# Two attention layers with depthwise convolutions: taps loaded whole, and one image's group norm and tokens moved ahead of the other's last projection

### Which function is being tuned?

```python
x = x + _L0_conv_ref(_gn(x), ...)       # qkv with low-rank parts, attention, projection
x = x + _L1_conv_ref(_gn(x), ...)
# inside _L1_conv_ref
qkv = x @ w_qkv.T + b_qkv               # then split by heads into q, k, v
q = layer_norm(dwconv3x3(q, w_pool_q), g_q, b_q)
k = layer_norm(dwconv3x3(k, w_pool_k), g_k, b_k)
v = layer_norm(dwconv3x3(v, w_pool_v), g_v, b_v)
attn = softmax(q * scale @ k.T + rel_h + rel_w)
o = attn @ v + q
return o @ w_proj.T + b_proj
# _gn: group norm over 32 groups, mean and variance over one image
```

### What does the change do?

The banded matrix conv_w is built on the host's side of the layout and comes from memory in three transfers, one for each of q, k and v; conv_rows, its clearing, its seven transfers and the three copies go. In layer 0's last steps the mean of image 0 stands ahead of the projections (1, 1) and (1, 2), its variance ahead of (1, 2), and the q and k tokens of image 0 are made there too, in bank b. The group norm of image 0 is applied ahead of image 1's residual. Behind, image 1's q and k tokens, convolutions 0 and 1, and both images' v tokens follow each other; VectorE sums and centres k's convolution earlier; and the numbers of idle matmuls of layer 1 are others.

```diff
...
         ("max", 0): 6,
-        ("mean", 1): 3, ("var", 1): 1, ("xn", 1): 2, ("conv", 0): 4, ("conv", 1): 4, ("conv", 2): 5, ("ln", 0): 1, ("ln", 1): 4, ("rel", 1, 0): 1, ("rel", 1, 1): 0,
+        ("mean", 1): 5, ("var", 1): 4, ("xn", 1): 8, ("conv", 0): 4, ("conv", 1): 4, ("conv", 2): 5, ("ln", 0): 1, ("ln", 1): 4, ("rel", 1, 0): 1, ("rel", 1, 1): 0,
         ("aug", 1): 0, ("max", 1): 6}
...
                   fill[2], ("scoresT", *divmod(2 * part + 3, PAIRS)), fill[3]]
-    steps += [("values", 1, 1), ("project", 1, 0), ("values", 1, 2), ("project", 1, 1)]
-    steps += [("mean", 0, 0), ("project", 1, 2), ("var", 0, 0)] if layer == 0 else [("project", 1, 2)]
+    steps += [("values", 1, 1), ("project", 1, 0), ("values", 1, 2)]
+    steps += [("mean", 0, 0), ("project", 1, 1), ("var", 0, 0), ("early", 0, 0), ("early", 0, 1), ("project", 1, 2)
+              ] if layer == 0 else [("project", 1, 1), ("project", 1, 2)]
     return [step for step in steps if step]
...
 USES_A += [("v", i) for i in range(G)] + attention_uses_a(0)
-USES_A += [("qkv", t, i) for t in range(2) for i in range(G)]
+USES_A += [("qkv", t, 1) for t in range(2)]
 USES_A += [("ln", t, i) for t in range(2) for i in range(G)]
...
 USES_B = [("rel", 0, 0), ("rel", 0, 1)] + attention_uses_b(0)
-USES_B += [("conv", 0), ("conv", 1), ("rel", 1, 0), ("rel", 1, 1)] + attention_uses_b(1)
+USES_B += [("early", t) for t in range(2)] + [("conv", 0), ("conv", 1), ("rel", 1, 0), ("rel", 1, 1)] + attention_uses_b(1)
 NUM_A = {use: n for n, use in enumerate(USES_A)}
...
         rel_w = sb("rel_w", [CK, 4, NF, HC])
-        conv_rows = sb("conv_rows", [HALO, HALF, TR])
         conv_w = sb("conv_w", [HALO, TR, HALF])
...
         out_w_loaded, conv_loaded, y_stored = sem("out_w_loaded"), sem("conv_loaded"), sem("y_stored")
-        conv_w_ready, conv_cleared, borders_set, idle_set, rows_padded, probs_padded, ones_set = sem("conv_w_ready"), sem("conv_cleared"), sem("borders_set"), sem("idle_set"), sem("rows_padded"), sem("probs_padded"), sem("ones_set")
+        borders_set, idle_set, rows_padded, probs_padded, ones_set = sem("borders_set"), sem("idle_set"), sem("rows_padded"), sem("probs_padded"), sem("ones_set")
+        conv_w_loaded = [sem(f"conv_w_loaded{t}") for t in range(3)]
         lora_made, w_ready, rel_w_ready = sem("lora_made"), sem("w_ready"), sem("rel_w_ready")
...
-        conv_loads += [(conv_rows[mh * W:(mh + 3) * W, mh * W:(mh + 1) * W], a["conv_block"]) for mh in range(ROWS)]
-
         @block.sync
...
-            sp.wait_ge(conv_cleared, 1)
             for dst, src in conv_loads:
                 sp.dma_start(dst, src).then_inc(conv_loaded, 16)
+            for t in range(3):
+                rows = slice(t * HD, (t + 1) * HD)
+                sp.dma_start(conv_w[:, rows], a["conv_w"][:, rows]).then_inc(conv_w_loaded[t], 16)
             sp.wait_ge(q_high_ready, 4)
...
                 cols = slice(2 * i0, 2 * (i0 + n))
-                keep_warm(bank_b[0][:, 0], WARM["mean", layer])
+                keep_warm(bank_b[0][:, layer], WARM["mean", layer])
                 pe.wait_ge(stats_ready, G * layer + i0 + n)
...
                 dst = gn_tile(layer, i0, n, 1)[0]
-                keep_warm(bank_b[0][:, 0], WARM["var", layer])
+                keep_warm(bank_b[0][:, layer], WARM["var", layer])
                 if i0:
...
                     pe.wait_ge(rstd_ready, layer * i0 + 1)
+                elif layer:
+                    pe.wait_ge(attn_taken, G * QUADS)
                 mm(dst, gmean, mv[:, 1, cols], start=True, stop=False)
...
                         (project_attn if layer else project0)(i, n)
+                    elif product == "early":
+                        tokens_qkv(n, 0)
                     elif product == "mean":
...
             def tokens_qkv(t, i):
-                use = ("qkv", t, i)
                 if t == 2:
...
                     pe.wait_ge(biases_taken, 1)
+                elif i == 0:
+                    dst = tile_b(("early", t))[:, 0]
+                    b_wait_free(pe, ("early", t))
                 else:
-                    dst = tile_a(use)
-                    a_wait_free(pe, use)
+                    dst = tile_a(("qkv", t, i))
+                    a_wait_free(pe, ("qkv", t, i))
                 if t == 0:
-                    keep_warm(dst, WARM["xn", 1])
+                    keep_warm(dst, WARM["xn", i])
                     pe.wait_ge(xn_ready, G + i + 1)
...
                                  w_qkv1[0:rows, k, t * C:(t + 1) * C], start=(k == 0), stop=(k == 1))
-                ins.then_inc(v_tokens_full if t == 2 else a_full_of(use), 1)
+                ins.then_inc(v_tokens_full if t == 2 else b_full_of(("early", t)) if i == 0 else a_full_of(("qkv", t, i)), 1)
...
                     pe.wait_ge(v_tokens_taken, G)
-                pe.wait_ge(conv_w_ready, t + 1)
+                pe.wait_ge(conv_w_loaded[t], 16)
                 if t < 2:
-                    for i in range(G):
-                        a_wait_done(pe, ("qkv", t, i))
+                    b_wait_done(pe, ("early", t))
+                    a_wait_done(pe, ("qkv", t, 1))
                 for b, n in np.ndindex(2, HD // 2):
...
             group_norm_var(1, 1, 1)
-            tokens_qkv(0, 0)
             tokens_qkv(0, 1)
+            tokens_qkv(1, 1)
             convolve(0)
-            tokens_qkv(1, 0)
-            tokens_qkv(1, 1)
             convolve(1)
+            tokens_qkv(2, 0)
+            tokens_qkv(2, 1)
             channels(0)
-            tokens_qkv(2, 0)
             relative(1, 0)
...
             channels(1)
-            tokens_qkv(2, 1)
             convolve(2)
...
                     normalise(layer, 1, 2)
+                    group_norm_apply(1, 0, 1)
                     for c in range(2):
...
                     statistics(1, 1)
-                    group_norm_apply(1, 0, 1)
                 else:
...
             variance(0)
+            channel_sums(1)
             scale(0)
-            channel_sums(1)
+            centre(1)
             channels_q()
-            centre(1)
             variance(1)
...
             def take_qkv(t, i):
-                use = ("qkv", t, i)
                 if t == 2:
                     act.wait_ge(v_tokens_full, i + 1)
+                    src, done = bank_c[:, i], v_tokens_taken
+                elif i == 0:
+                    b_wait_full(act, ("early", t))
+                    src, done = tile_b(("early", t))[:, 0], b_done_of(("early", t))
                 else:
-                    a_wait_full(act, use)
-                src = bank_c[:, i] if t == 2 else tile_a(use)
+                    a_wait_full(act, ("qkv", t, i))
+                    src, done = tile_a(("qkv", t, i)), a_done_of(("qkv", t, i))
                 s.activation(conv_in[:, :, t * HD:(t + 1) * HD, i, :],
                              src[0:HALO, 0:2 * C].rearrange("p (z r h) -> p z r h", z=2, h=NH), ACT.Copy
-                             ).then_inc(v_tokens_taken if t == 2 else a_done_of(use), 1)
+                             ).then_inc(done, 1)
...
             attention(0)
+            take_qkv(0, 0)
+            take_qkv(1, 0)
             group_norm_rstd(1, 1, 1)
-            take_qkv(0, 0)
             take_qkv(0, 1)
-            take_qkv(1, 0)
+            take_qkv(1, 1)
             square(0)
-            take_qkv(1, 1)
             ln_rstds(0)
...
             relative(1, 1)
-            take_qkv(2, 0)
+            for i in range(G):
+                take_qkv(2, i)
             for i in range(G):
...
                 s.activation(high[:, 1, i].bitcast(F32R), full[0:CK, 1, i], ACT.Copy).then_inc(k_high_ready, 1)
-            take_qkv(2, 1)
             square(2)
...
                         v.tensor_tensor(attn[:, i, q, 0:T], attn[:, i, q, 0:T], sums[:, q, 0:T], ALU.mult).then_inc(attn_ready, 1)
-
-            def conv_taps(t):
-                rows = slice(t * HD, (t + 1) * HD)
-                v.tensor_copy(conv_w[:, rows].rearrange("p m t -> p t m"), conv_rows[:, :, rows]).then_inc(conv_w_ready, 1)
...
                                 ALU.subtract).then_inc(q_low_ready, 1)
-            v.memset(conv_rows[:], 0.0).then_inc(conv_cleared, 1)
-
-            pool.wait_ge(conv_loaded, 16 * len(conv_loads))
-            conv_taps(0)
             attention(0)
-            conv_taps(1)
-            conv_taps(2)
             for i in range(G):
...
             conv_block[i, mw + j - 1, mw] = taps[i, j]
+    conv_w = np.zeros((HALO, TR, HALF), np.float32)
+    for mh in range(ROWS):
+        conv_w[mh * W:(mh + 3) * W, :, mh * W:(mh + 1) * W] = conv_block.reshape(3 * W, W, TR).transpose(0, 2, 1)
     arrays = {
...
         "b_o1": arr("L1_conv_b_proj"),
-        "conv_block": conv_block.reshape(3 * W, W, TR),
+        "conv_w": conv_w,
     }
...
```

### Where does the old version spend its time?

How to read it: one execution, slowest core, us unless ns; L and a number is a source line. 1 busy time by engine, 2 the same in 40 slices (tenths; PEclk the granted TensorE clock), 3 DMA queues, 4 the chain that set the end, 5 groups by cost and what they waited for, 6 DMA issues and landing times.

```text
span 130.5 us, 2400 instructions; the slowest of 8 cores (128.0 to 130.5 us)
## 1 busy us (share of the span) xinstructions
PE 111.3 (85%) x920; PEld 86.5 (66%) x920; DVE 78.1 (60%) x192; ACT 57.3 (44%) x97; POOL 35.9 (28%) x38
## 2 busy tenths in 40 slices
PE   6998999549899989847479999999967899999960
PEld 2563489446867768435268979886955777788740
DVE  5965356317576984646960458799158576982251
ACT  0609775301558785401021050775031768755620
POOL 8960494000006423109900000600015600221110
PEclk9999999965579999999999999999999689999998
DMA  3890055575980000000000000037566100000011
GB/s 89 186 252 9 0 164 153 178 216 158 204 190 5 0 0 5 3 0 0 0 0 0 5 0 0 12 81 214 167 199 186 46 0 8 0 5 0 0 45 47
DMA packets 7022, 9.22 MB, mean 71 GB/s; under 512 B 903, under 2 KB 6265, under 8 KB 7012
## 3 DMA queue, kind: packets, MB, share of 16 engines
q1 hardware_dynamic: 7012, 9.08, 25.8%
HBM read 2.98 MB, written 0.30 MB: 25 GB/s over the span
## 4 chain that ended last, share of the span: by engine, by line
PE 51%; DVE 14%; SPq 11%; issue 11%; ACT 5%; DMA 4%; POOL 2%; DVEq 0%
SPq L377 10%; PE bank_a L502 7%; PE bank_b L457 6%; PE bank_b L535 5%; PE bank_b L686 4%; PE bank_b L526 4%; PE bank_a L561 4%; PE bank_a L665 4%; PE bank_c L553 4%; ACT probs L1079 3%; PE bank_b L490 3%; PE bank_a L584 3%; DMA q_aug<-rel 2%; DMA k_aug<-low 2%; POOL attn L1215 2%
## 5 line engine op out<-in xcount | busy, mean ns | idle before, releaser
L842 DVE TENSOR_REDUCE neg_max<-bank_a 98x2 f32<-98x392 f32 x40 | 21.0, 558 | 8.4 <-PE bank_a L502 7.8
L1079 ACT ACTIVATE probs<-bank_b 98x784 f32<-98x784 f32 x24 | 19.2, 823 | 11.2 <-PE bank_b L535 11.1
L502 PE MATMUL bank_a<-k_aug,q_aug 128*98 128x196 f32 x80 | 16.0, 310 | 0.2
L535 PE MATMUL bank_b<-q_aug,k_aug 128*98 128x196 f32 x96 | 14.5, 278 | 1.2 <-ACT q_aug L1057 1.1
L1215 POOL TENSOR_TENSOR attn<-attn,sums 128x196 f32<-128x196 f32 x11 | 6.6, 599 | 30.5 <-DVE sums L867 30.5
L1057 ACT ACTIVATE q_aug<-bank_b 4x784 fp32r<-4x784 f32 x12 | 9.7, 808 | 11.7 <-PE bank_b L526 11.7
L1219 POOL COPY conv_w<-conv_rows 126x1568 f32<-126x1568 f32 x3 | 9.2, 3118 | 19.3 <-DMA conv_rows<-in_conv_block 19.3
L502 PEld LDWEIGHTS bank_a<-k_aug,q_aug 128*98 128x98 f32 x80 | 11.6, 200 | 4.1 <-DVE neg_max L842 2.3
L457 PE MATMUL bank_b<-idle 128*128 128x512 bf16 (+1 forms) x47 | 12.9, 404 | 1.5 <-DVE idle L967 1.2
L535 PEld LDWEIGHTS bank_b<-q_aug,k_aug 128*98 128x98 f32 x96 | 11.7, 178 | 2.0 <-ACT q_aug L1057 2.0
L553 PE MATMUL bank_c<-probs,v_aug 128*32 128x196 f32 x192 | 11.3, 334 | 0.0
(11 more groups left out here) (116 smaller groups left out, 191.8 us busy)
## 6 DMA issues: line engine op xcount, KB each, us to landing
q_aug<-rel SPq DMA_DIRECT2D x16, 128.6 KB
q_aug<-high SPq DMA_DIRECT2D x8, 147.0 KB
k_aug<-high SPq DMA_DIRECT2D x8, 147.0 KB
conv_rows<-in_conv_block SPq DMA_DIRECT2D x7, 110.2 KB
q_aug<-low SPq DMA_DIRECT2D x4, 147.0 KB
k_aug<-low SPq DMA_DIRECT2D x4, 147.0 KB
w_o<-in_w_o SPq DMA_DIRECT2D x2, 288.0 KB
w_qkv<-in_w_qkv SPq DMA_DIRECT2D x1, 432.0 KB
```

Of the source, the lines that this page charges most:

```text
L502: ins = mm(tile_a(use)[0:HALF, z * T:(z + 1) * T], q_aug[:, n // 2, i, n % 2, z * HALF:(z + 1) * HALF], k_aug[:, n // 2, i, n % 2, :], sta ...
L535: ins = mm(tile_b(use)[0:HALF, m, z * T:(z + 1) * T], k_aug[:, p, i, m, z * HALF:(z + 1) * HALF], q_aug[:, p, i, m, :], start=True, stop=True)
L842: v.tensor_reduce(neg_max[:, i, n // 4, :, n % 4], tile_a(use)[0:HALF, 0:2 * T].rearrange("p (z t) -> p z t", z=2), AX_X, ALU.max, negate= ...
L1079: s.activation(probs[0:HALF, pair % PROBS].rearrange("p m z t -> p m (z t)"), tile_b(use)[0:HALF, :, 0:2 * T], ACT.Exp).then_inc(b_done_of ...
```

### How long did it take before?

| | |
|---|---|
| time, median of 2 | 133.41 us (133.34 to 133.49) |
| the profiled execution | 132.45 us, span of its slowest core 130.5 us |
| busy: PE, DVE, ACT, POOL | 85%, 60%, 44%, 28% |
| chain that ended last | PE 51%, DVE 14%, DMA queue of SyncE 11%, issue 11%, ACT 5% |
| POOL, clearing conv_rows | 4.02 us, from 16.89 us |
| POOL, the three copies into conv_w | 3.1 us each, at 40.3, 59.2 and 62.1 us |
| convolutions 0, 1 and 2 on TensorE | end at 73.4, 79.8 and 94.4 us |
| first scores of layer 1 | start at 97.57 us |

### What happened to the run time?

The kernel now needs 2.4% more time.

| | before | after |
|---|---|---|
| time, median | 133.34 us (10 runs) | 136.42 us (11 runs) |
| ratio, 95% interval | | 1.0235 (1.0193 to 1.0276) |
| the profiled execution, span of its slowest core | 132.45 us, 130.5 us | 135.21 us, 133.2 us |
| busy: PE, DVE, POOL | 111.3, 78.1, 35.9 us | 116.6, 74.8, 23.0 us |
| idle matmuls into bank b (L457 before, L458 after) | 47, 12.9 us | 63, 17.1 us |

The account below looks back on a forecast made before the run. One serial path, from image 1's last projection through q's chain to k_aug, was taken to bound the kernel. Attention of layer 1 starting 1.75 us later gave 135.2 us, plus 0.1 for the clock: 135.3, range 131.8 to 137.2.

Parts of the forecast that it names:

- the clock's term: Before layer 1's attention: TensorE may idle about 3 us instead of 1.2, the clock dips somewhat more afterwards; 0.1 us added.
- The stall: VectorE's two scalings of image 0 stretch to 4.09 us beside POOL's tap copies; the 3.2 us between them should vanish.
- The path: Serial path from image 1's last projection to k_aug, which layer 1's attention waits for: attention starts 1.75 us later.
- the projection's delay: Image 1's last projection, behind image 0's variance, 6 warm matmuls and two token products, ends near 63.0 instead of 60.2.
- the forecast's sum: From image 1's mean at 64.8, through output bias, warm matmuls, tokens and convolution 0, to channels_q at 83.8 against 82.05.
- The 8 idle matmuls ahead of image 1's tokens: Before image 1's tokens, 8 warm matmuls instead of 2 cover the scaling, counted on the path at 0.215 us each.
- a deep dip: Longer idle before layer 1's attention brings layer 0's dip, first steps 9.4 us against 8.15: 136.5 us; over 2% slower 0.30.

### Why was the prediction nearly right, and which term was wrong?

The prediction was 135.3 us, with 131.8 to 137.2 as its range; measured were 136.42 us against 133.34. The direction and most of the mechanism held; the size of the clock's term did not, and it is what lies between the forecast and the measured time.

- **The stall.** It was forecast that VectorE's scaling of image 0 is held 3.2 us by GpSimd's two tap copies, and that this goes with them. After the change the two scalings take 0.67 us instead of 4.09. With the whole taps alone, in the old order, the path to convolution 0 was 1.5 us shorter and the kernel took 131.48 us; with the copies put back into the new order one scaling was held for both copies (5.75 us instead of 0.36) and the kernel took 142.64 us. That the whole taps alone gained so little of it has a cause that the forecast did not have: a stretch of some 3 us at half clock, there on six of eight cores before, was hidden by the stall and then lay on the path (the output bias took 2.12 us instead of 1.16). The Trainium skill ("SBUF — State Buffer", "SBUF: two separate sides") says that VectorE and GpSimd share a pair of ports as an exclusive lock: a GpSimd instruction and a VectorE instruction of a kind that needs the pair do not overlap, and whichever starts first has it for the whole instruction. The traces agree that the scaling waits in full and is not merely slowed. But by that alone it would have waited for the end of the copy under way; measured, it waited for the end of the next copy too, in the kernel before (3.80 us, begun 2.3 us into a copy of 3.1 us) as well as with the copies put back (5.75 us), and the measurement decides.
- **The path.** The forecast was 1.75 us later at layer 1's first scores, because the last projection stands behind image 0's tokens and more idle matmuls stand on the path. Measured from layer 0's last attention copy, the first scores come 44.1 to 44.2 us after it on four cores and 45.1 on four, instead of 42.5 to 42.7; convolution 0 comes 17.15 instead of 15.6. On the four cores with a whole clock up to there this is 1.5 us. It was weighed rightly that the projection's delay and the removed stall nearly cancel: with the changed order and whole taps but the old numbers of idle matmuls, convolution 0 came at 15.6 us, exactly as before. What tips it are the idle matmuls ahead of the means and variances, 5 and 4 instead of 3 and 1: 1.43 us of the 1.54. On the path stand those ahead of image 0's mean, image 0's variance and image 1's variance; the forecast's sum names only the last of these three, so its nearly right 1.75 us is in part luck.
- **The 8 idle matmuls ahead of image 1's tokens.** The forecast put them on the path too. Taking six of them away gained 0.11 us; they lie beside the root and the scaling that the tokens wait for anyway.
- **The clock: the term that was mis-sized.** It was forecast that TensorE would wait about 3 us instead of 1.2 ahead of layer 1's attention, and 0.1 us was added for it; a deep dip was named only as the way to a slower end, with 136.5 us. The wait was 2.96 us, and the dip came: on four of eight cores TensorE had a granted clock of 0.50 for some 7 to 10 us from about the first scores on, and the part from there to the end took 33.8 to 34.3 us instead of 32.1. For that slower end the forecast had set 9.4 us, the first steps of layer 0's attention in a deep dip, against 8.15 us for the same steps of layer 1. On the slowest core they now took 9.39 us in layer 1 (98.94 to 108.33). On the other four the clock fell earlier and the first scores came 1 us later. With this wait and an earlier one filled by idle matmuls the clock stayed whole there, all cores took 32.1 to 32.4 us, and the kernel took 134.42 us. So the term measures 2.0 us against a whole clock, and 1.3 us against the slowest core before, instead of 0.1. The 8.15 us were read on that core and held a shorter dip already; on core 0, with a whole clock, the same steps took 7.38 us.

**The main cause.** The kernel became 3.1 us slower through its added idle matmuls: with only the numbers ahead of the means and variances put back (3 and 1), and all else of the change kept, it took 133.64 us, ratio 1.001 (0.998 to 1.004) to before. Taking them back gained 2.8 us (136.42 less 133.64): 1.4 us directly on the path, and by subtraction 1.4 us through the clock. In the changed kernel the clock falls on four cores at the start of layer 1's attention, which then takes 1.6 to 2.1 us longer, and on the other four from about 84 to 94 us, long enough to make TensorE late by 1 us. With these idle matmuls taken back it falls on seven of eight cores near 84 us for only some 7 us, and that fits into the time that TensorE has to spare ahead of k_aug. The long wait for k_aug is the new order's: TensorE waits 2.7 to 3.0 us with the added idle matmuls and without them, on cores whose clock is whole up to there. The other way out is shown too: with the added ones kept and 18 more put into TensorE's two later waits, the kernel took 134.42 us. The removed stall and the new order without the added idle matmuls come out even.

What stays open: why the clock falls earlier on one core and later on another in the same kernel, with the same waits, and why it stays low for longer with the added idle matmuls; the runs show where it falls and what that costs, not what decides it. The order's own cost is 1.5 us on the path by subtraction (15.6 us with it, 14.1 without, at the same numbers of idle matmuls but for those ahead of image 0's tokens). The 14.1 us hold a half clock that slows the output bias from 1.16 to 2.12 us; without it the order's cost would be near 2.5 us, an estimate from these numbers. Which of its parts costs that, the late projection or the convolutions in a row, was not tried.

### What carries over to other kernels?

An idle matmul ahead of a wait is free only while it is shorter than the wait; moved order changes which waits are there, so the numbers have to be read anew from the chain, and one that shows up in the chain is a cost. When a change lengthens a wait of TensorE just ahead of a stage that TensorE bounds, price the stage at half clock, not at the old one: here 3 us of waiting cost up to 2 us more afterwards. Where TensorE has time to spare, compare what the half clock takes with that time; only the excess costs. And a large copy on GpSimd is off the path only as long as no VectorE instruction of the blocked kind starts beside it.

### What did the runs show of the hardware?

- The half clock has no fixed price. Near 84 us, where transfers are waited for, some 7 us of it cost nothing (first scores 42.4 to 42.7 us after the last attention copy with it, 42.5 to 42.7 without), and some 10 us of it, in the changed kernel, cost 1 us (45.1 against 44.1 to 44.2): TensorE had 2.7 to 3.0 us to spare there. Inside layer 1's attention it cost 0.8 to 1.0 us for a stretch of some 3 us, 1.4 to 1.6 us for some 7, and 2.0 to 2.1 us for some 10.
- A stall can hide a half clock. In the kernel before, six of eight cores were granted 0.50 for some 3 us around 60 us, and convolution 0 came no later on them than on the other two. With the taps whole and nothing else changed, such a stretch lay on the path of all eight cores: on core 6 the output bias, in the shadow of the stall before, took 2.12 us instead of 1.16, and of the 3.2 us of stall only 1.5 us were gained.
- VectorE's scaling (96x196 fp32, SBUF to SBUF, 0.36 us alone) was held until GpSimd's second copy was done whenever it started beside the first of the two: 3.3 to 3.8 us on the eight cores before, where it started 2.3 to 2.9 us into the first copy, and 5.73 to 5.76 us with the copies put back into the new order, where it started 0.36 us into it. Reductions from PSUM that ran beside the copy at 40.3 us kept their 0.53 to 0.57 us.
